# Graph attention with routed experts: where routed rows lie, when low parts are made, how many banks take slot results, and where the adds go

**Profiler page.** How to read it: one execution, slowest core, us unless ns; L and a number is a source line. 1 busy time by engine, 2 the same in 40 slices (tenths; PEclk the granted TensorE clock), 3 DMA queues, 4 the chain that set the end, 5 groups by cost and what they waited for, 6 DMA issues and landing times. The chain is left out here.

```text
span 1017.7 us, 20747 instructions
## 1 busy us (share of the span) xinstructions
PE 936.4 (92%) x6686; PEld 568.9 (56%) x6750; DVE 675.2 (66%) x2002; ACT 726.6 (71%) x913; POOL 554.3 (54%) x485
## 2 busy tenths in 40 slices
PE   2697999999999999999999999989977999999993
PEld 1364444444444444444444446556755899898872
DVE  6777777888787978778877774755753743343331
ACT  4544989999999899998999995755424645545551
POOL 6647397676666666676665797400561733223311
PEclk9898999999999999999999999999987999999997
DMA  9587765753538553567267546591444333322313
GB/s 294 166 256 205 209 221 189 252 199 132 188 106 288 181 197 113 189 215 254 88 202 263 185 143 234 184 422 53 161 155 152 88 55 59 50 45 49 47 31 99
DMA packets 74298, 168.43 MB, mean 166 GB/s; under 512 B 13586, under 2 KB 42386, under 8 KB 68242
## 3 DMA queue, kind: packets, MB, share of 16 engines
q1 hardware_dynamic: 50354, 97.99, 29.3%
q0 software_dynamic: 19984, 67.93, 21.9%
q10 hardware_dynamic: 3856, 1.19, 0.5%
HBM read 120.84 MB, written 61.96 MB: 180 GB/s over the span
## 5 line engine op out<-in xcount | busy, mean ns | idle before, releaser
L1081 DVE CUSTOM_DVE_ANT_0 masked<-ps,maskA 128x512 f32<-128x512 f32 x512 | 346.6, 688 | 98.5 <-PE ps L1802 96.2
L1600 ACT ACTIVATE masked<-masked,negmax 128x2048 f32<-128x2048 f32 x128 | 256.6, 2005 | 33.5 <-DVE negmax L1087 30.6
L1802 PE MATMUL ps<-ks,qs 96*128 96x512 f32 x512 | 257.7, 537 | 13.6 <-DVE piecemax L1081 13.4
L1703 ACT ACTIVATE weights<-ps 128x1024 f32<-128x1024 f32 x256 | 248.8, 1010 | 21.9 <-PE ps L1827 21.5
L1825 PE MATMUL ps<-qs,ks 98*128 98x512 f32 x512 | 226.4, 502 | 1.7 <-DMA qs<-shift_lo 1.7
L1827 PE MATMUL ps<-maskB,identb 128*128 128x512 bf16 x448 | 176.7, 394 | 0.0
L1802 PEld LDWEIGHTS ps<-ks,qs 96*128 96x128 f32 x512 | 99.3, 194 | 97.3 <-DVE piecemax L1081 82.7
L967 POOL DMA_INDIRECT sum_rows<-y,ids x39 | 62.9, 1613 | 139.6 <-DVE y L1312 115.9
L1839 PE MATMUL ps<-weights,v_all 128*32 128x256 f32 x2048 | 137.0, 385 | 0.0
L806 POOL TENSOR_SCALAR maskB<-adjB 128x1024 bf16<-128x1024 int32 x32 | 116.6, 3643 | 37.3 <-DMA adjB<-in_adjT 34.0
L1827 PEld LDWEIGHTS ps<-maskB,identb 128*128 128x128 bf16 x512 | 50.1, 98 | 128.6 <-issue 126.6
(11 more groups left out here) (231 smaller groups left out, 1152.0 us busy)
## 6 DMA issues: line engine op xcount, KB each, us to landing
expert_rows<-pad_rows POOLq DMA_DIRECT2D x73, 272.0 KB, 5.9
split_weights<-whl POOLq DMA_DIRECT2D x36, 512.0 KB, 3.4
adjA<-in_adj SPq DMA_DIRECT2D x16, 1024.0 KB, 7.2
adjB<-in_adjT SPq DMA_DIRECT2D x32, 512.0 KB, 5.7
wall<-split_weights SPq DMA_DIRECT2D x16, 1024.0 KB, 16.5
wch<-in_w1T POOLq DMA_DIRECT2D x14, 512.0 KB, 5.8
wch<-in_w2T POOLq DMA_DIRECT2D x14, 512.0 KB, 6.2
xr<-expert_rows SPq DMA_DIRECT2D x16, 272.0 KB, 2.7
```

Source lines behind the costliest of these rows:

```text
L1081: dve.tensor_tensor_reduce(masked[:, a % 2, k * 512:(k + 1) * 512], ps[:, u % 2, :], maskA[:, a, k * 512:(k + 1) * 512], 1.0, NO_EDGE, ALU ...
L1600: act.activation(masked[:, a % 2, :], masked[:, a % 2, :], ACT.Exp, bias=negmax[:, h % 2, a:a + 1], accum_out=rowsum[:, h % 4, a:a + 1]).t ...
L1703: act.activation(weights[:, j % 4, :, :], ps[:, 2 + 2 * (j % 2):4 + 2 * (j % 2), :], ACT.Exp).then_inc(weights_ready, 1)
L1802: pe.matmul(ps[:, u % 2, :], qs[0:KR, h % 4, a * P:(a + 1) * P], ks[0:KR, h, k * 512:(k + 1) * 512], start=True, stop=True)\
```

**Old kernel.**

- median of 3 runs: 1019.02 us
- the profiled execution's own time: 1019.45 us
- its span in the profile: 1017.7 us
- TensorE (PE) busy: 936.4 us, 92%
- VectorE (DVE) busy: 675.2 us, 66%
- ScalarE (ACT) busy: 726.6 us, 71%
- GpSimd (POOL) busy: 554.3 us, 54%
- mean granted TensorE clock: 0.973 of full speed

**Reference program.**

```python
x = x + _L0_gnn_ref(_layernorm(x), ...)          # attention and the dense layer
# routed experts, on xn = _layernorm(x)
topk_vals, topk_idx = jax.lax.top_k(xn @ gate_w.T, 2)
comb = zeros((2048, 8)).at[rows, topk_idx].add(softmax(topk_vals))
for e in range(8):
    h = gelu(xn @ w1[e].T + b1[e], approximate=False)
    out = out + comb[:, e:e + 1] * (h @ w2[e].T + b2[e])
return x + out
```

**Patch.** The routed rows' buffer `xr`, the expert biases `b2b` and a scratch table `past` change places within one region, so that `xr` no longer overlaps block 3's rows of the dense layer. The first two loads of routed rows are issued ahead of the second part of the last expert's weights, and no longer wait for block 3's new x. In block 3's dense layer, VectorE makes all eight low parts ahead of block 2's `send`, and block 1's `send` comes ahead of the first two; ScalarE and TensorE take block 2's normalising and transpose one chunk sooner. Slots from the third on write their results to two banks of the accumulator in turn. `sum_rows` goes away: x and the adds go straight into `out`, padding rows (whose numbers lie past the last row) are dropped by the transfer's bounds check, and the last copy is gone.

```diff
-        sum_rows = dram("sum_rows", [T + PR, D], F32)
-        b2b = at("b2b", [P, E, D], F32, M_ADJA)
+        b2b = at("b2b", [P, E, D], F32, M_ADJA + 8704)
-        past = at("past", [P, 3, LATER, 2 * E], F32, M_ADJA + 8 * KB + 4352)
+        past = at("past", [P, 3, LATER, 2 * E], F32, M_ADJA)
-        xr = at("xr", [P, 2, 2, ROW], F32, M_ADJA + 8 * KB)
+        xr = at("xr", [P, 2, 2, ROW], F32, M_ADJA + 4352)
+        def y_bank(j):
+            return 4 if j < 3 else 4 + j % 2
         def adds_to(j, q, a):
-            return 1 + sum(1 for i in range(j) if i % 2 == q and a < wide(i))
+            return sum(1 for i in range(j) if i % 2 == q and a < wide(i))
...
 # store_x1 (SyncE)
-                    sp.dma_start(sum_rows[b * TB:(b + 1) * TB, :].rearrange("(a p) d -> p a d", p=P),
+                    sp.dma_start(out[b * TB:(b + 1) * TB, :].rearrange("(a p) d -> p a d", p=P),
...
                 sp.wait_ge(down_done, 2 * 4 - 1)
                 load_expert_layer(sp, 2, 0, experts_in)
+                for j in range(2):
+                    load_rows(j)
                 sp.wait_ge(down_done, 2 * 4)
                 load_expert_layer(sp, 2, 1, last_in)
-                sp.wait_ge(x1_ready, TPB * NB)
-                for j in range(2):
-                    load_rows(j)
                 store_x1(3)
...
-                sp.dma_start(out[:, :], sum_rows[0:T, :]).then_inc(out_done, 16)
-                sp.wait_ge(out_done, 16)
...
 # GpSimd
                 gap_power(3)
-                for q in range(2):
-                    for a in range(2):
-                        to = T + (2 * q + a) * (P // 2)
-                        pool.dma_start(sum_rows[to:to + P // 2, :], pad_rows[0:P // 2, 0:D])\
-                            .then_inc(added[q][a], 16)
                 scatter(3)
...
                     for a in range(2):
-                        pool.wait_ge(added[1 - q][a], 16 * adds_to(j, 1 - q, a))
+                        at_least(pool, added[1 - q][a], 16 * adds_to(j, 1 - q, a))
                     for a in range(wide(j)):
                         pool.indirect_dma_start(
-                            out=sum_rows[:, :], in_=y4[:, q, a, :], in_offset=None,
+                            out=out[:, :], in_=y4[:, q, a, :], in_offset=None,
                             out_offset=bass.IndirectOffsetOnAxis(ap=ids[:, q, a, :], axis=0),
-                            bounds_check=T + PR - 1, compute_op=ALU.add).then_inc(added[q][a], 16)
+                            bounds_check=T - 1, oob_is_err=False, compute_op=ALU.add).then_inc(added[q][a], 16)
...
 # VectorE, weigh
-                        dve.scalar_tensor_tensor(out=y4[:, q, a, :], in0=ps[:, 4, a * D:(a + 1) * D],
+                        dve.scalar_tensor_tensor(out=y4[:, q, a, :], in0=ps[:, y_bank(j), a * D:(a + 1) * D],
...
 # VectorE, the order of block 3's dense layer
                 new_moments(2)
-                split_hidden(3, 0)
-                split_hidden(3, 1)
                 send(1)
-                for f in (2, 3, 4):
+                for f in range(5):
                     split_hidden(3, f)
                 choose_first(2)
                 choose_second(2)
-                split_hidden(3, 5)
-                split_hidden(3, 6)
+                for f in range(5, FC):
+                    split_hidden(3, f)
                 send(2)
-                split_hidden(3, 7)
                 early_table()
...
 # ScalarE
                     hidden_high(3, f)
-                    if f == 2:
+                    if f == 1:
                         normalise_x(2)
-                    elif f == 3:
+                    elif f == 2:
                         copy_xnT(2)
...
 # TensorE, second_half
-                    pe.wait_ge(y_ready, 1 + tiles_to(j))
+                    pe.wait_ge(y_ready, 1 + tiles_to(j if j < 3 else j - 1))
...
-                                mm = pe.matmul(ps[:, 4, a * D:(a + 1) * D], gT4[j % 2][:, g, m, a * P:(a + 1) * P],
+                                mm = pe.matmul(ps[:, y_bank(j), a * D:(a + 1) * D], gT4[j % 2][:, g, m, a * P:(a + 1) * P],
...
                     hidden(3, f)
                     if f == 0:
                         ranks(1)
+                    elif f == 3:
+                        turn_xn(2)
                     elif f == 4:
-                        turn_xn(2)
-                    elif f == 5:
                         gates(2)
```

More of the change, by code:

```diff
@@ L419, in graph_attention_and_experts @@
         added = [[sem(f"added{q}{a}") for a in range(2)] for q in range(2)]
-        out_done = sem("out_done")
         MB = HC // 2
@@ L1303, in weigh @@
                     for a in range(wide(j)):
-                        dve.wait_ge(added[q][a], 16 * adds_to(j, q, a))
+                        at_least(dve, added[q][a], 16 * adds_to(j, q, a))
                     for a in range(wide(j)):
-                        dve.scalar_tensor_tensor(out=y4[:, q, a, :], in0=ps[:, 4, a * D:(a + 1) * D],
+                        dve.scalar_tensor_tensor(out=y4[:, q, a, :], in0=ps[:, y_bank(j), a * D:(a + 1) * D],
                                                  scalar=1.0 / WSCALE, in1=b2b[:, e, :], op0=ALU.mult,
```

**After the run.** The edit hardly moved the run time (-0.48%).

The changed kernel takes 1012.23 us (median of 17 runs, 1009.23 to 1018.58) against 1017.94 us (17 runs, 1014.73 to 1020.68): ratio 0.9952, 95% interval 0.9936 to 0.9967. That is faster by 3.4 to 6.5 us by the interval (5.7 us between the medians), where 14.5 us were forecast, and outside the range that was given. The profiled execution took 1013.48 us, with a span of 1011.7 us.

The account below looks back on a forecast made before the run. TensorE was taken to set the order of work, apart from two hand-overs ahead of the expert slots and the tail. 9.0 + 4 + 1.5 = 14.5 us off 1019.02 gave 1004.5 us, 8 times in 10 between 999.5 and 1009.5.

Parts of the forecast that it names:

- in which nothing else runs: Tail: from the last copy's issue at 1008.68 to the span's end at 1017.7; adding into out removes all 9.0 us.
- Dropped padding rows: Tail: the last slots are mostly padding, so their adds should land sooner, 1 to 2 us (1.5 in the sum).
- The second bank: Tail: removes TensorE's 1.40 us wait, but the last add waits 3.15 us for the add before it; counted as nothing.
- The hand-over to the experts: Before the expert slots, TensorE idles 6.51 us; routed rows in other memory come near 766 instead of 770: 4 us.
- about 763: Hand-over: when the routed rows' load can go, once block 2's last scatter has landed; it went out at 766.90.
- The low parts ahead of the send: Dense layer, TensorE's 4.98 us wait at 750.29: saves about 2 us there, all turning into waiting for routed rows.
- a microsecond later: Hand-over: block 2's scatters come this much later, as its send moves behind three more low parts.
- The feared slowdown: Expert slots: adds holding GpSimd 5 us instead of 1.55 cost 46 us over 16 slots, 1050 us; chance of slower 0.03.

**Why the prediction was wrong: GpSimd's closing drain stood behind the copy.**

The forecast was 14.5 us less (1004.5 us): 9.0 us for the last copy, 4 us for an earlier start of the experts, 1.5 us for adds of padding rows that are dropped. Measured were 1012.23 us against 1017.94 us, ratio 0.9952 (0.9936 to 0.9967): 5.7 us less between the medians, 3.4 to 6.5 us by the interval. The profiles' spans differ by 5.98 us: 4.08 us for the copy, 0.33 us for a shorter drain, 1.11 us for the dropped padding rows and the second bank together, and 0.46 us that came from ahead of the last slots.

**The main cause is a step that was wrong as it stood: that the 9.0 us from the copy's issue at 1008.68 us to the end are time "in which nothing else runs".** GpSimd's closing drain ran in them, from 1004.5 to 1013.4 us. (`DRAIN` is an instruction in GpSimd's queue at the line of the program's closing barrier.) The timeline does not list it, but the view of the closing barrier's line has it with 8876 ns. The copy outlasted it by 3.9 us only. With the copy gone, the drain ends the program: from 1002.94 us for 8.54 us, to 1011.48, with the span over at 1011.72, while SyncE had nothing to do from 1006.3 us on. Per span the copy's removal took off 4.08 us, not 9.0. With the end changed alone, and everything else as before, the kernel took 1012.99 us against 1018.91 us (ratio 0.9937, 0.9914 to 0.9961): as much as the whole change gave, as far as the intervals tell. And with GpSimd's last three rounds of adds left out, which held padding rows alone (0.00 MB moved), the drain ran from 987.1 to 995.4 us beside TensorE's work; the kernel took 1004.9 us (ratio 0.9862), and the span ended 1.6 us after TensorE's last product instead of 10.9 us.

The Trainium skill, page "VectorE: DVE Perf Modes", section "The DRAIN you can't avoid", puts the drains that the runtime adds around a kernel at about 12 ns on all five engines. SyncE's 7 ns and VectorE's 17 ns are of that size here; GpSimd's 8542 ns, ScalarE's 1086 ns and TensorE's 928 ns are not, so for this kernel the measurement decides. They stand at a line of the program itself, so they need not be the drains that the page counts.

**Dropped padding rows, 1.5 us forecast: right in kind, and 1.1 us in size.** The last add but one, of padding rows alone, landed in 2.68 instead of 3.80 us, 1.12 us less, and the last add followed it by 3.59 instead of 4.70 us, for which it took the second bank too. The last add's own landing no longer counts, as the drain outlasts it. The drain itself was 8.54 instead of 8.88 us, a term that the forecast did not have; that the dropped rows are the reason isn't shown.

**The second bank, forecast at nothing:** nearly so. TensorE's wait of 1.40 us fell to 0.40 us. The last add still waited for the landing of the one before it (2.05 us). With the old end and two banks it still followed the add before it by 4.70 us, so the bank alone moved nothing, as forecast. But with the end changed and one bank kept, that last add had to wait for its result instead, and started 0.6 us later: once the landing was short, the bank mattered by that much.

**The hand-over to the experts, 4 us forecast: the step that missed is that the routed rows come near 766 us, on a landing "about 763".** Two things ate it.
- The landing. The step took it that block 3's new x held back the load of routed rows. In the trace of before, the last scatter of block 2 landed at 765.80 us, later than that x was ready (765.1 us), and that ended the wait; so the new place in memory alone frees nothing while the scatter lands so late. Scatters landed in 2.4 us while nothing else moved. But once 1 MB of expert weights was issued among them, the next ones took 5.7 to 3.6 us and the last one 4.25 us, to 764.60 us; in the kernel before, where the weights were issued at 758.3 us, the last two took 5.7 and 6.5 us. With that load left out, the last scatter landed in 2.47 us, and the rows' load went out 3.6 instead of 5.3 us after the scatter's issue. Another microsecond goes from the landing to the load's issue, in which SyncE reads the table, and 2.70 us to the rows' own landing: the transposes began at 768.38 us, 1.61 us sooner than before, not 4.
- The clock. TensorE idled ahead of the transposes, 6.51 us before and 7.85 us now. In both kernels the granted clock was 0.50 from 770 to 776 us, the lower of its two levels (1.2 GHz), and it rose soon after, to 1.00 for 776 to 778 us before and 0.84 now. At the higher level 24 such products took 2.78 us. The earlier start moved more of the first 24 into the slow stretch, and they took 5.12 instead of 4.15 us. So 1.39 us of an earlier start were 0.42 us at their end. With the stretch filled by matmuls nobody reads, the clock was 1.00 until after the first transposes, which took 0.66 instead of 1.12 us; it then fell all the same in the waits that were left, and the products took 4.46 us. That the half clock made them slow is shown; that one filler gives it all back is not.

With everything changed but the end, the kernel took 1019.03 us against 1018.91 us (ratio 1.0005, 0.9986 to 1.0023).

**The low parts ahead of the send** did what was forecast: with all eight low parts made ahead of block 2's send, the wait before the dense layer's last part fell from 4.98 to 2.19 us, the part began 2.07 us sooner, and all of it became waiting for the routed rows. Block 2's last scatter was issued 1.06 us later, as forecast ("a microsecond later").

**The feared slowdown**, that the bounds check would hold GpSimd for 5 us an add, did not come: an add held it 1.54 us, as before (1.55).

What stays open: what the 6.5 to 7.1 us of GpSimd's drain are spent on. No run here had an end without indirect transfers by GpSimd, so whether they are its reason wasn't tried.

**What to carry to other kernels.**

When a last transfer is to be removed, don't take its whole length: look at the closing barrier's line for the drain of every engine, and count only what the transfer outlasts the latest of them by. An engine with a long drain should finish its part of the program early, so that the drain runs beside the others' work; here three rounds of adds of nothing but padding, at the very end, cost 9.3 us of the tail behind TensorE (10.9 against 1.6 us), about what the copy was meant to save. And an earlier start after an idle stretch is worth what is left once the clock is counted: read where the first instructions behind the wait end, not only where they start.

**What the runs showed of the hardware.**

GpSimd's closing drain took 6.5 to 7.1 us beyond its last work in all eight kernels, whether its last transfers had landed (6.77) or not (6.78 in the changed kernel), and whether the other engines still worked (6.53) or had ended.

Scatters of GpSimd nearly stood still behind a large transfer of SyncE. The DMA view of the changed kernel for 756 to 759 us (queue: packets, MB, share of 16 engines), right after the 1 MB load was issued at 755.3 us:

```profile
q1 hardware_dynamic: 90, 0.74, 81.6%
q0 software_dynamic: 1, 0.00, 0.0%
```

and for 759 to 762 us:

```profile
q0 software_dynamic: 190, 0.57, 47.8%
q1 hardware_dynamic: 54, 0.31, 30.1%
```

From 753 to 756 us, ahead of the load's first packets, queue 0 had moved 134 packets. It moved 1 in the next 3 us, and 190 in the 3 us after that. With the load left out, the last scatter landed in 2.47 instead of 4.25 us. The Trainium skill, page "DMA: Bandwidth & Descriptors", section "Queues, rings and completion order", says that each DMA engine takes turns between the queues that have work for it, a packet at a time. Taking turns doesn't show in the first of these stretches, only in the second; why, the records do not tell.
